# Combine weights spread by a DMA row instead of TensorE, and every engine's order laid out for an output two passes later

### Which function is being tuned?

```python
x = x + gnn(layernorm(x), adj)
x = x + moe(layernorm(x))

def gnn(x, adj, eps, W1, b1, W2, b2):
    h = (1.0 + eps) * x + einsum('bnm,bmd->bnd', adj, x)
    h = relu(h @ W1 + b1)
    return h @ W2 + b2

def moe(tokens, router_w, w1, b1, w2, b2):      # output includes its own tokens
    probs = softmax(tokens @ router_w.T)
    rw, re = top_k(probs, 2);  rw = rw / rw.sum(-1)
    combine = zeros(N, E).at[arange(N)[:, None], re].set(rw)
    out = tokens
    for e in range(E):
        h = gelu(tokens @ w1[e] + b1[e])
        y = h @ w2[e] + b2[e]
        out = out + combine[:, e:e + 1] * y
    return out
```

### Which lines change?

- The `spread` matmuls, their selection matrix and their two PSUM banks are gone. The transposed weights go to a copy `c_whole`, by one DMA as a row of 4,096 numbers into DRAM (`write_row`), and by four DMAs, two experts each, back onto all 128 partitions of a doubled SBUF buffer `c_bc` (`read_rows`). `weigh` reads that buffer.
- The weights of all four token tiles lie side by side, so one transpose replaces four; the `mb2` bias matmul of 512 columns becomes four of 128.
- GpSimd computes the gap of the two best logits and the combine weights, which VectorE did.
- LayerNorm 2 is applied by two whole-tile operations instead of four of 128 columns with scalars per partition.
- The banks set free hold the adjacency transposes. `g_sb` has 8 buffers instead of 4.
- Every engine has a new order: the `down` of a group all run in the pass after its `up`, and its output is transposed and stored two passes after. Two closing passes are added. SyncE issues row, reads, loads and stores in one order.

```diff
-        g_sb = sb("g_sb", [P, DEPTH, TOK])
+        c_row = nc.dram_tensor("c_row", (1, E * TOK), F32, kind="Internal").ap()
+        c_bc = sb("c_bc", [P, 2, E, TOK])
+        g_sb = sb("g_sb", [P, E, TOK])
...
+            def write_row(i):
...
+                sp.wait_ge(c_whole_ready, i.count(1, 1))
...
+                sp.dma_start(c_row[0:1, :], c_whole[WHOLE * PART:(WHOLE + 1) * PART, :]).then_inc(c_flat, 16)
+            def read_rows(i, q):
...
+                sp.wait_ge(c_flat, i.count(16, 16))
...
+                sp.dma_start(c_bc[:, i.parity, q * PAIR:(q + 1) * PAIR, :].rearrange("p e t -> p (e t)"),
+                             c_row[0, columns].partition_broadcast(P)).then_inc(cb_in[q], 16)
...  SyncE, one pass
+                read_rows(b, 1)
+                read_rows(b, 2)
+                if not opened(f, 3):
+                    load(f, x_view, adj_view)
+                read_rows(b, 3)
+                store(a, out_view)
+                write_row(i)
+                read_rows(i, 0)
...  GpSimd, one pass
+                residual(b)
+                if not opened(n, 2):
+                    ln1_rstd(n)
+                    add_bias(n)
+                if not opened(i, 1):
+                    ln2_rstd(i)
+                add_self(nc.gpsimd, pool, f)
+                gap_first(i)
+                combine_weights(i)
...  VectorE
             def weigh(i, e):
...
-                dve.wait_ge(cb_ps, i.count(E, e + 1))
+                dve.wait_ge(cb_in[e // PAIR], i.count(16, 16))
...
-                nc.vector.tensor_tensor(gc[:, e % DEPTH, :], g_sb[:, e % DEPTH, :], bankC[e % 2][:],
+                nc.vector.tensor_tensor(gc[:, e % DEPTH, :], g_sb[:, e, :], c_bc[:, i.parity, e, :],
                                         ALU.mult).then_inc(gc_ready, 1)
...  TensorE
-            def spread(i, e):
-                pe.wait_ge(cT_ready, i.count(1, 1))
-                after(pe, gc_ready, i.count(E, e))
-                for q in range(2):
-                    mm(bankC[q][:], sel[:, e + q, :], cT[:], True, True).then_inc(cb_ps, 1)
...  TensorE, one pass
+                router(i)
+                aggregate(n)
                 up(i, 0)
                 up(i, 1)
+                down(b, 0)
+                output_transposes(a)
+                bias(b)
+                adj_transposes(f, 0)
+                ffn1(n, 0)
+                ffn1(n, 1)
                 up(i, 2)
+                down(b, 1)
+                weight_transpose(i)
+                ffn2(n)
                 up(i, 3)
+                down(b, 2)
+                down(b, 3)
                 up(i, 4)
+                down(b, 4)
+                adj_transposes(f, 1)
+                up(i, 5)
+                up(i, 6)
+                down(b, 5)
                 z_transposes(n)
+                down(b, 6)
                 up(i, 7)
                 down(b, 7)
```

More of the change, by code:

```diff
@@ L69, in gnn_moe_block @@
     DEPTH = 4
-    ROW_TILE = 32
-    CR = 2 * ROW_TILE
+    PAIR = 2
+    PARTS = 4
+    HIGH, LOW, AGAIN, WHOLE = range(PARTS)
+    PART = E * T
+    assert PARTS * PART == P
     x_rows = x.rearrange("g (c p) d -> p (g c) d", p=P)
@@ L91, in gnn_moe_block @@
         eps1 = sb("eps1", [P, 1])
+        one = sb("one", [P, 1])
         half = sb("half", [P, T])
+        plus = sb("plus", [P, T])
         minus = sb("minus", [P, T])
@@ L223, in gnn_moe_block @@
         lg_ps = sem("lg_ps")
+        lg_copied = sem("lg_copied")
         lg_ready = sem("lg_ready")
+        top_ready = sem("top_ready")
+        first_ready = sem("first_ready")
+        top_cut = sem("top_cut")
+        rest_ready = sem("rest_ready")
+        chosen_ready = sem("chosen_ready")
         gap_ready = sem("gap_ready")
         th_ready = sem("th_ready")
-        top_step = sem("top_step")
+        route_step = sem("route_step")
         cT_ps = sem("cT_ps")
+        c_whole_ready = sem("c_whole_ready")
         cT_ready = sem("cT_ready")
-        cb_ps = sem("cb_ps")
+        c_flat = sem("c_flat")
+        cb_in = [sem(f"cb_in{q}") for q in range(E // PAIR)]
         h_ps = sem("h_ps")
@@ L240, in gnn_moe_block, with run, opened, absent @@
         o_stored = sem("o_stored")
-        CLEARED, DIAG, CONSTS, SMALL_SETUPS, SETUPS, TOP_STEPS = 6, 8, 13, 7, 11, 9
+        CLEARED, CONSTS, DIAG, SETUPS, ROUTE_STEPS = 8, 9, 11, 7, 6
         block = ctx.enter_context(nc.Block())
[L246 to L261, removed]
+        def run(eng, iteration):
+            for c in range(4):
+                iteration(Step(None, c))
+            with eng.Fori(0, (GROUPS - 8) // 2) as k:
+                iteration(Step(k, 4))
+                iteration(Step(k, 5))
+            for c in range(GROUPS - 4, GROUPS + 2):
+                iteration(Step(None, c))
+        def opened(s, groups):
+            return s.k is None and s.c < groups
+        def absent(s):
+            return s.k is None and not 0 <= s.c < GROUPS
         def after(eng, what, count):
@@ L285, in rows, with views @@
                 return view
+            def views(n, array):
+                return None if absent(n) else rows(n, array)
             def load(n, x_view, adj_view):
+                if absent(n):
+                    return
+                after(sp, xb_ready, n.count(1, -1))
+                after(sp, xn_ready, n.count(1, -1))
+                after(sp, adjT_ps, n.count(GG, -GG))
                 sp.dma_start(x_sb[:, n.parity], x_view).then_inc(x_in[n.parity], 16)
                 sp.dma_start(adj_sb[:, n.parity], adj_view).then_inc(adj_in[n.parity], 16)
+            def write_row(i):
+                if absent(i):
+                    return
+                sp.wait_ge(c_whole_ready, i.count(1, 1))
+                for q in range(E // PAIR):
+                    after(sp, cb_in[q], i.count(16, 0))
+                sp.dma_start(c_row[0:1, :], c_whole[WHOLE * PART:(WHOLE + 1) * PART, :]).then_inc(c_flat, 16)
+            def read_rows(i, q):
+                if absent(i):
+                    return
+                sp.wait_ge(c_flat, i.count(16, 16))
+                after(sp, gc_ready, i.count(E, PAIR * (q + 1) - 2 * E))
+                columns = slice(q * PAIR * TOK, (q + 1) * PAIR * TOK)
+                sp.dma_start(c_bc[:, i.parity, q * PAIR:(q + 1) * PAIR, :].rearrange("p e t -> p (e t)"),
+                             c_row[0, columns].partition_broadcast(P)).then_inc(cb_in[q], 16)
             def store(m, out_view):
+                if absent(m):
+                    return
                 sp.wait_ge(o_ready, m.count(1, 1))
@@ L305, in _ @@
             sp.wait_ge(pool_const, CLEARED)
-            for row in (0, E, ROW_TILE, ROW_TILE + E):
-                sp.dma_start(mb2_sb[row:row + E, :], mb2_rows).then_inc(b2_rows, 16)
+            for part in (HIGH, LOW, AGAIN):
+                for t in range(T):
+                    sp.dma_start(mb2_sb[part * PART + t:(part + 1) * PART:T, t, :], mb2_rows).then_inc(b2_rows, 16)
+            third = first.at(2)
+            load(third, rows(third, x_rows), rows(third, adj_rows))
             def iteration(i):
+                a, b, f = i.at(-2), i.at(-1), i.at(2)
+                out_view, x_view, adj_view = views(a, out_rows), views(f, x_rows), views(f, adj_rows)
                 if i.k is not None:
-                    sp.lower_val(i.count(1, 1))
+                    for plus in (-1, 0, 1, 2):
+                        sp.lower_val(i.count(1, plus))
                     sp.lower_val(i.count(GG, GG))
[L314 to L331, removed]
+                    for s in (b, i):
+                        sp.lower_val(s.count(16, 0))
+                        sp.lower_val(s.count(16, 16))
+                        for q in range(E // PAIR):
+                            sp.lower_val(s.count(E, PAIR * (q + 1) - 2 * E))
+                read_rows(b, 1)
[6 more added lines that the diff above has]
+                read_rows(i, 0)
+            run(sp, iteration)
             sp.wait_ge(o_stored, 16 * GROUPS)
@@ L378, in _ @@
             const(nc.gpsimd.memset(ln_eps[:], LN_EPS))
+            const(nc.gpsimd.memset(plus[:], 0.5))
+            const(nc.gpsimd.memset(one[:], 1.0))
             const(nc.gpsimd.memset(mb2_sb[:], 0.0))
             assert const.n == CLEARED
+            const(nc.gpsimd.memset(lg[:], LOWEST))
+            assert const.n == CONSTS
             pool.wait_ge(eps_landed, 16)
@@ L385, in _ @@
             first = Step(None, 0)
+            second, third = first.at(1), first.at(2)
             ln1_rstd(first)
[L387 to L393, removed]
+            pool.wait_ge(adjT_ps, GG)
+            add_self(nc.gpsimd, pool, second)
             pool.wait_ge(b2_landed, 16)
             add_bias(first)
[L396 to L410, removed]
-            def iteration(i):
[L413 to L425, removed]
+            ln1_rstd(second)
+            ln2_rstd(first)
+            add_bias(second)
+            def iteration(i):
```

(179 more changed lines are left out.)

469 lines of the change are left out of this document (166 added, 303 removed).

### Where does the old version spend its time?

How to read it: one execution, slowest core, us unless ns; L and a number is a source line. 1 busy time by engine, 2 the same in 40 slices (tenths; PEclk the granted TensorE clock), 3 DMA queues, 4 the chain that set the end, 5 groups by cost and what they waited for, 6 DMA issues and landing times.

```text
span 382.9 us, 7130 instructions
## 1 busy us (share of the span) xinstructions
PE 354.1 (92%) x1843; PEld 288.8 (75%) x1843; DVE 331.5 (87%) x1078; ACT 253.3 (66%) x460; POOL 124.9 (33%) x175
## 2 busy tenths in 40 slices
PE   0577799999999999999999999999999999999895
PEld 0465588888787878878787878878788887878674
DVE  1777978989999898989989898999989899997984
ACT  1233686777768676785868677786867678586663
POOL 5517401606143250705225160613425070431100
PEclk9989999999999999999999999999999999999998
DMA  6422000302103030300203030110303030000001
GB/s 183 128 83 84 0 1 3 110 2 64 47 2 110 0 110 0 107 2 27 82 0 110 0 110 0 47 63 0 110 0 110 0 100 10 24 3 2 27 1 57
DMA packets 28242, 18.35 MB, mean 48 GB/s; under 512 B 1042, under 2 KB 28228, under 8 KB 28228
## 3 DMA queue, kind: packets, MB, share of 16 engines
q1 hardware_dynamic: 27904, 17.98, 15.2%
q10 hardware_dynamic: 324, 0.21, 0.3%
HBM read 13.99 MB, written 4.19 MB: 47 GB/s over the span
## 4 chain that ended last, share of the span: by engine, by line
PE 55%; DVE 26%; issue 8%; ACT 4%; POOL 3%; DMA 2%; DVEq 1%; SPq 0%; POOLq 0%; ACTq 0%
PE bankY L894 13%; PE bankH L894 12%; PE bankB L894 10%; PE bankA L894 10%; PE bankC L894 4%; DVE gc L741 4%; DVE z L670 3%; DVE gc_lo L747 3%; DVE gap L706 3%; PE bankO L967 2%; POOL rs L364 2%; DMA adj_sb<-in_adj 2%; ACT adjT L434 2%; DVE st L656 2%; DVE st L619 2%
## 5 line engine op out<-in xcount | busy, mean ns | idle before, releaser
L483 ACT ACTIVATE g_sb<-bankH,mb1T 128x512 f32<-128x512 f32 x128 | 85.3, 682 | 37.8 <-PE bankH L894 36.3
L747 DVE TENSOR_TENSOR gc_lo<-gc,gc_hi 128x512 fp32r<-128x512 f32 x128 | 89.7, 711 | 7.6 <-ACT gc_hi L491 7.3
L491 ACT ACTIVATE gc_hi<-gc 128x512 fp32r<-128x512 f32 x128 | 80.5, 631 | 18.8 <-DVE gc L741 15.0
L741 DVE TENSOR_TENSOR gc<-g_sb,bankC 128x512 f32<-128x512 f32 x128 | 86.4, 681 | 5.1 <-DVE chosen L718 2.6
L362 POOL TENSOR_TENSOR ve<-mv,ln_eps 128x4 f32<-128x4 f32 x16 | 3.2, 202 | 187.5 <-DVE mv L661 187.5
L894 PE MATMUL bankY<-gc_hi,w_lo 128*128 128x512 f32 x128 | 53.2, 416 | 1.2 <-DVE gc_lo L747 1.2
L894 PE MATMUL bankH<-zT_hi,w_lo 128*128 128x512 f32 x128 | 53.1, 415 | 0.0
L894 PE MATMUL bankY<-gc_lo,w_hi 128*128 128x512 f32 x128 | 50.8, 397 | 0.0
L894 PE MATMUL bankY<-gc_hi,w_hi 128*128 128x512 f32 x128 | 50.7, 396 | 0.0
L894 PE MATMUL bankH<-zT_lo,w_hi 128*128 128x512 f32 x128 | 50.7, 396 | 0.0
L894 PE MATMUL bankH<-zT_hi,w_hi 128*128 128x512 f32 x128 | 50.4, 394 | 0.0
(11 more groups left out here) (137 smaller groups left out, 649.4 us busy)
## 6 DMA issues: line engine op xcount, KB each, us to landing
adj_sb<-in_adj SPq DMA_DIRECT2D x16, 512.0 KB, 4.0
x_sb<-in_x SPq DMA_DIRECT2D x16, 256.0 KB, 3.0
out<-o_sb SPq DMA_DIRECT2D x16, 256.0 KB, 2.3
w_sb<-in_L_ffn_w SPq DMA_DIRECT2D x2, 512.0 KB, 8.2
W_sb<-in_L_gnn_W ACTq DMA_DIRECT2D x1, 128.0 KB, 5.5
W_sb<-in_L_gnn_W SPq DMA_DIRECT2D x1, 128.0 KB, 10.3
b_bc<-in_L_gnn_b ACTq DMA_DIRECT2D x1, 64.0 KB, 6.5
mb_sb<-in_L_ffn_b SPq DMA_DIRECT2D x4, 4.0 KB
```

What stands on the lines that cost most here:

```text
L483: nc.scalar.activation(g_sb[:, e % DEPTH, :], bankH[e % 2][:], ACT.Gelu, bias=mb1T[:, e:e + 1]).then_inc(g_ready, 1)
L491: nc.scalar.activation(gc_hi[:, e % DEPTH, :], gc[:, e % DEPTH, :], ACT.Copy).then_inc(hi_ready, 1)
L741: nc.vector.tensor_tensor(gc[:, e % DEPTH, :], g_sb[:, e % DEPTH, :], bankC[e % 2][:], ALU.mult).then_inc(gc_ready, 1)
L747: nc.vector.tensor_tensor(gc_lo[:, e % DEPTH, :], gc[:, e % DEPTH, :], gc_hi[:, e % DEPTH, :].bitcast(F32), ALU.subtract).then_inc(lo_read ...
```

### What were the times without the change?

| what | value |
| --- | --- |
| time, median of 3 runs | 384.01 us (382.66 to 384.56) |
| profiled execution: own time, span | 384.65 us, 382.9 us |
| PE (TensorE matmul) busy | 354.1 us, 92% of the span |
| DVE (VectorE) busy | 331.5 us, 87% |
| ACT (ScalarE) busy | 253.3 us, 66% |
| POOL (GpSimd) busy | 124.9 us, 33% |
| DMA moved | 18.35 MB |
| chain that ended last | PE 55%, DVE 26%, issue 8%, ACT 4% |

### What was predicted before the run?

The prediction took TensorE to bound the passes before and after: 384 us, less 26 us over 14 full passes, plus 6 us given back at the ends, makes 364 us, with 353 to 377 us in 8 of 10 cases.

### Faster or slower?

Faster: a run takes 7.3% less time than it did.

The changed kernel takes 356.44 us (median of 354.81 to 358.37), against 384.01 us before: the ratio is 0.9274, with a 95% interval of 0.9246 to 0.9303. That is 27.6 us faster. The profiled execution took 357.44 us, with a span of 355.6 us.

A forecast was written before the change was run, and what follows sets the result against it.

The forecast's parts named there:

- TensorE bounds the pass: In the passes before, TensorE is busy 99.0 of 100 us, VectorE 92.4; TensorE was to stay the bound after the change.
- the gain of a pass: Four pairs of spread matmuls at 0.46 us leave TensorE: 1.84 us off 21.91 us; 14 full passes give 26 us.
- loss at the ends: The last group drains alone and the first pass has no downs to fill it: about 6 us given back.
- VectorE falls to about 18.5 us a pass: VectorE's 20.2 us a pass falls to about 18.5 as gap, combine weights and part of LayerNorm 2 leave it.
- The transposes and the bias: On TensorE, weight transposes shrink and the bias is cut into shorter matmuls; the two were let cancel.
- The rival, that VectorE waits for the weights' path of two DMAs: VectorE waits 3 us a pass for the weights' some 6 us path: pass 23 us, about 400 us; slower 0.08.

### Why was the prediction right?

The forecast was 364 us, from 353 to 377; 356.4 us was measured. The main cause: TensorE sets the pass of the changed kernel, the change takes 2.0 us of its work out of each pass, and the new order lets TensorE use it. With eight matmuls of the spread's size put back into each pass of the changed kernel, TensorE was busy without a gap, the pass (from one group's z transposes to the next's) rose from 19.45 to 21.05 us and the kernel to 375.3 us: 18.8 of the 27.6 us. Neither half does this alone: the old order without the spread gained 8 us, and all the other changes, with the spread's work put back, some 9 us; together they gained 27.6 us.

- **"TensorE bounds the pass" was right of the changed kernel, and too simple of the kernel before.** There TensorE was busy for 99% of a pass, yet with the spread done only once, its result read for every group and the order left as it was, the kernel took 376.4 us and the pass 21.47 us instead of 21.90: TensorE then waited for VectorE and ScalarE in every pass. The prediction took the gain of a pass from TensorE's rows alone; that needed the new order, which it counted only as a loss at the ends.
- **"VectorE falls to about 18.5 us a pass" was close, its reason was not.** It has 17.7 us of work. But with the gap, the weights and LayerNorm 2 all back on VectorE as they were, the new order still held a pass of 19.75 us and 358.0 us in all. More helps that operations no longer meet GpSimd's: VectorE's old operations make 18.3 us a pass in the new order and 19.9 us in the old one without the spread. This is shown for the four operations that apply LayerNorm 2, which took 1.97 us beside GpSimd's addition to the adjacency and 1.11 us where GpSimd was idle; for the others it is argued from their means. GpSimd's share of the change is a loss: with the weights back on VectorE the kernel took 351.8 us, 4.7 us less, 1.8 us of it at the start and 3.5 us at the end.
- **The mis-sized term is the gain of a pass: 1.84 us forecast, 2.45 us measured.** The forecast took one pair of spread matmuls, 0.46 us, for all four; the four held TensorE for 2.03 us. The aggregation, with TensorE's waits inside and behind it, fell from 2.01 to 1.62 us, a gain that the forecast did not have. The transposes and the bias nearly cancel as assumed (0.41 to 0.10 us, and 0.23 to 0.48 us). Eight matmuls put back cost only 1.60 us a pass because they fill 0.27 us of waits and gaps that the changed kernel has. Thirteen passes make 31.9 us, where the prediction had 14 x 1.84 = 26 us.
- **The loss at the ends came near in its sum, in part by luck: 6 us forecast, 6.8 - 2.3 = 4.5 us measured.** The start got shorter, not longer; why was not looked into. At the end TensorE is idle for 9.4 us instead of 5.4 and busy for 2.8 us longer. Some of this is not the drain of the last group: TensorE idles for 3.4 us until GpSimd has the last weights and then runs at half clock for 5.8 us. With the transpose of these weights moved behind three other blocks the end got 1.8 us shorter, since other waits took the place of this one; with the weights on VectorE 3.5 us.
- **The rival, that VectorE waits for the weights' path of two DMAs, did not come.** The path takes 1.4 + 5.9 us, and VectorE waits for it for 2.7 us in the whole span, because the order calls for it late: in one pass the weights are transposed at 195.89 us, and the first weigh (the product of an expert's GELU output with its weights) that reads them starts at 204.06 us.
- **A danger that the prediction missed:** the path also moves weigh's operand from PSUM to SBUF. In the old order that alone cost 22 to 23 us (406.9 us): a weigh beside GpSimd's residual then took 1.79 us instead of 0.68. In the old order the removal and the move together took 401.0 us, slower than before; in the new order the move is part of a kernel of 356.4 us.

What stays open is which part of the new order does it: the places of VectorE's and GpSimd's operations, the banks set free for the adjacency transposes, the eight buffers of `g_sb`, or the later output. The shorter aggregation points to the adjacency's banks and copies, and to the weights' transposes that no longer stand behind it, but no run parts these. Single engines' orders were not swapped.

### What carries over to other kernels?

An engine that is busy for 99% of a pass need not be worth its removed work: where a second engine stands at 92% in a fixed order, look at what it will be waited for first, or measure the removal alone before the order is changed. Before an operand moves from PSUM to SBUF, see which VectorE operations will then read two SBUF tiles, and what GpSimd runs beside them. Small operations on a chain that TensorE waits for may be better on the busier VectorE than on a GpSimd that it can shut out.

### What did the runs show of the hardware?

- Two engines' waiting can look like work: VectorE's gap of 128x4 numbers lasted 0.85 us beside GpSimd's bias addition, and 0.17 us in the old order with weigh's operand in SBUF, where it fell 0.9 us after that addition had ended; GpSimd's 128x32 subtraction lasted 3.15 us beside five VectorE operations in a row, and 0.64 us in the passes. The Trainium skill, page "SBUF — State Buffer", section "Who interferes with whom", states that such contention is an exclusive lock and that the order of issue decides who blocks; here GpSimd's subtraction, issued 0.04 us after the first of the five, ended only 0.1 us after the last of them.
- After 3.4 us in which TensorE did almost nothing, its granted clock was 0.50, the level of 1.2 GHz, for the next 5.8 us of solid matmuls, and starts were 0.43 us apart instead of 0.23. In the run where the transpose came later and the wait was cut up (none over 1.4 us), it stayed at 1.00.
- Four reads of 512 KB a pass, from one row of DRAM to all partitions, came with a rise of the moved data from 18.35 to 52.30 MB and of the landing of the adjacency loads from 4.0 to 7.6 us. TensorE waited for none of it directly between 100 and 300 us (1.2 us for z was all); GpSimd waited 79.8 us for the loads over the whole span, and with the weights back on VectorE TensorE waited three times, 3.3 us in all, for GpSimd's addition behind them.
